# Middle stages rebuilt: context quantised under the first attention's end, statistics by tile, weight halves by GpSimd, up sums in the latent loop

**Profile.** One profiled execution on the slowest core, in us unless ns is written; L12 is line 12 of the kernel. 1 busy time (PEld: TensorE's weight loads), 2 busy tenths in 40 slices (PEclk: granted clock), 3 DMA queues, 4 the chain that ended last, 5 costly groups with the idle time before them and its releaser, 6 DMA issues.

```text
span 1507.6 us, 23079 instructions
## 1 busy us (share of the span) xinstructions
PE 1325.7 (88%) x7050; PEld 681.1 (45%) x7050; DVE 1060.1 (70%) x2033; ACT 696.1 (46%) x1694; POOL 671.8 (45%) x664
## 2 busy tenths in 40 slices
PE   4889799999999647668878998979999999999868
PEld 2444344444444223436655444535445455455444
DVE  3543788889889686758867333357888877888754
ACT  3221445445444232447778444445555555554321
POOL 2232567667665340013323432246665755655400
PEclk9999899999999976869999999989999999999989
DMA  6000476676675430500002000018777776777830
GB/s 238 28 29 27 91 147 128 145 151 130 144 153 112 81 105 1 223 0 2 0 1 112 28 28 28 0 32 180 146 150 159 147 168 135 156 169 144 149 64 28
DMA packets 380015, 149.30 MB, mean 99 GB/s; under 512 B 352122, under 2 KB 353786, under 8 KB 379443
## 3 DMA queue, kind: packets, MB, share of 16 engines
q1 hardware_dynamic: 378466, 147.96, 43.8%
q10 hardware_dynamic: 1488, 0.59, 0.1%
HBM read 63.58 MB, written 1.05 MB: 43 GB/s over the span
## 4 chain that ended last, share of the span: by engine, by line
PE 67%; DVE 13%; issue 9%; ACT 5%; POOL 4%; DMA 3%; DVEq 0%; ACTq 0%; SPq 0%; POOLq 0%
PE PS L634 13%; PE PS L635 13%; PE PS L636 13%; PE PS L833 9%; PE PS L848 6%; DVE arena L1691 3%; PE PS L854 2%; PE PS L651 2%; PE PS L876 2%; DVE arena L1675 2%; POOL arena L1359 2%; PE PS L799 1%; POOL arena L1430 1%; PE PS L682 1%; PE PS L954 1%
## 5 line engine op out<-in xcount | busy, mean ns | idle before, releaser
L634 PE MATMUL PS<-arena 128*128 128x512 f16 (+6 forms) x1164 | 432.5, 373 | 49.0 <-DVE arena L1833 16.0
L635 PE MATMUL PS<-arena 128*128 128x512 f16 (+6 forms) x1164 | 432.3, 373 | 0.0
L636 PE MATMUL PS<-arena 128*128 128x512 f16 (+6 forms) x1164 | 431.7, 372 | 0.0
L1430 POOL TENSOR_SCALAR arena<-arena 128x512 f16<-128x512 f32 (+1 forms) x256 | 280.6, 1096 | 178.8 <-DVE arena L1684 173.0
L1691 DVE SCALAR_TENSOR_TENSOR arena<-arena 128x512 f16<-128x512 f32 (+1 forms) x256 | 272.9, 1066 | 13.9 <-POOL arena L1430 13.2
L833 PE MATMUL PS<-arena 128*128 128x512 f16 x960 | 237.0, 379 | 5.8 <-DMA arena<-arena 5.5
L1211 ACT ACTIVATE arena<-PS,arena 128x768 f32<-128x768 f32 (+1 forms) x192 | 159.1, 829 | 169.5 <-DVE arena L1675 105.4
L1359 POOL TENSOR_TENSOR arena<-arena 128x512 f16<-128x512 f32 (+1 forms) x144 | 184.6, 1294 | 80.8 <-ACT arena L1114 45.7
L634 PEld LDWEIGHTS PS<-arena 128*128 128x128 f16 (+3 forms) x1164 | 116.8, 100 | 185.8 <-issue 52.6
L1675 DVE TENSOR_REDUCE arena<-PS 128x1 f32<-128x768 f32 (+1 forms) x192 | 165.1, 860 | 49.0 <-PE PS L636 48.2
L636 PEld LDWEIGHTS PS<-arena 128*128 128x128 f16 (+3 forms) x1164 | 116.4, 100 | 127.6 <-issue 13.0
(11 more groups left out here) (197 smaller groups left out, 1720.9 us busy)
## 6 DMA issues: line engine op xcount, KB each, us to landing
arena<-x_wq SPq DMA_DIRECT2D x16, 1024.0 KB, 6.0
arena<-x_wo SPq DMA_DIRECT2D x16, 1024.0 KB, 6.1
arena<-ctx SPq DMA_DIRECT2D x2, 2048.0 KB, 10.5
arena<-x_wk SPq DMA_DIRECT2D x2, 2048.0 KB, 12.3
arena<-x_wv SPq DMA_DIRECT2D x2, 2048.0 KB, 17.7
arena<-arena SPq DMA_TRANSPOSE x256, 3.7
arena<-f_up SPq DMA_DIRECT2D x1, 4096.0 KB, 14.5
arena<-f_down SPq DMA_DIRECT2D x1, 4096.0 KB, 25.0
```

What stands on the lines that cost most here:

```text
L634: pe.matmul(ps, lh, rh, start=first, stop=False)
L635: pe.matmul(ps, lh, rl, start=False, stop=False)
L636: return pe.matmul(ps, ll, rh, start=False, stop=last)
L1430: pool.tensor_scalar(m.split[:, h, 0, :], s.prob[:, prob_ring(a, k), :], inv[:, k % 4:k % 4 + 1], 1.0, ALU.mult, ALU.mult).then_inc(s.prob ...
```

**Old kernel.**

- median of 3 runs: 1508.2 us (1506.33 to 1513.43)
- the profiled execution: its time, its span: 1509.39 us, 1507.6 us
- granted clock, mean: 0.949
- busy PE, DVE, ACT, POOL: 88%, 70%, 46%, 45%
- chain that ended last: PE, DVE, issue, ACT, POOL, DMA: 67%, 13%, 9%, 5%, 4%, 3%

**Computes.**

```python
x = x + tanh(gx[0]) * rope_attention(ln(x), ctx, mask)            # 32 heads of 128
x = x + tanh(gf[0]) * (ln(x) @ dequant_fp4(packed, scales).T)     # fp16 weights
q1 = fake_quant(ln(x), s1, z1); q2 = fake_quant(ctx, s2, z2)      # (clip(round(v/s+z), 0, 255) - z) * s
x = x + tanh(gx[1]) * (q1 @ q2)
h = ln(x); gate = softmax(h @ Wg.T); thr = sigmoid(h @ Wt + bt) * 0.125
w = where(gate >= thr, gate - thr, 0); w = w / sum(w)             # 8 experts of rank 16
x = x + tanh(gf[1]) * (h @ Wb.T + b + 2 * sum_e w_e * (h @ A_e.T) @ B_e.T)
cq = ln(x) @ Wq_d; ckv = ctx @ Wkv_d                              # ranks 64 and 32, 16 heads
p = softmax((cq @ W_qk) . ckv / sqrt(32)); x = x + tanh(gx[2]) * (p @ (ckv @ Wv_u))
h = bitlinear(ln(x), w_up); x = x + tanh(gf[2]) * bitlinear(relu(h)**2, w_down)
# bitlinear: rows of the input in 8 bits by their maximum; weights clipped to [-1, 1] and
# rounded to {-1, 0, 1} times mean(abs(clipped weights)); both matrices are 2048 x 512
x = x + tanh(gx[3]) * rms_attention(ln(x), ctx, ln(x)); x = x + tanh(gf[3]) * top2_experts(ln(x))
```

**Change tried.** The context is loaded a tile at a time from the second body of the first attention on; POOL scales it in the last body, DVE clips it in the loop's tail, and POOL rounds and scales it back around the first norm. The input of the quantised product is normalised, quantised, transposed and multiplied tile by tile. The latents of the first context half are computed ahead of the second stage's products, those of the second half after the quantised product, and the low values after the expert product. PSUM is copied to SBUF by ACT for the expert weights, the latents and the low values, and POOL makes the low halves from these copies. A tile's norm statistics follow the update of that tile. The bias of the expert stage is added by POOL. The down matrix is loaded and summed first, and the up matrix is clipped, summed and given its limit inside the first body of the latent loop, where POOL rounds down first, then up. The core of the diff:

```diff
...
             def slot(i, n, first, units, tail):
+                if body_loads and not first and not tail and n == 2:
+                    body_loads(i)
...
+            def context_tile(i):
+                sp.wait_ge(S0.scored, 16 * i)
+                sp.dma_start(ctxq[:, i - 1, :], dram_rows(T["ctx"].rearrange("b s d -> (b s) d"))[:, i - 1, :])\
+                    .then_inc(ld_ctxq, 16)
...
-            turn_probabilities(sp, A0, M0, S0, weights0, packed_weights)
-            sp.wait_ge(x_done, XD[0])
...
-            sp.dma_start(ctxq, dram_rows(T["ctx"].rearrange("b s d -> (b s) d"))).then_inc(ld_ctxq, 16)
+            turn_probabilities(sp, A0, M0, S0, weights0, packed_weights, context_tile)
+            context_tile(NX)
+            for h in range(HG):
+                sp.wait_ge(landed[h], 16 * 4 * G)
             sp.dma_start(base1, dram_rows(T["f1_base"])).then_inc(ld_f1, 16)
-            sp.wait_ge(pad_ready, 1)
-            sp.dma_start(small1[:, 0, :], T["f1_A"].rearrange("e r d -> (e r) d")).then_inc(ld_f1, 16)
-            sp.dma_start(small1[0:E1, 1, :], T["f1_gate"]).then_inc(ld_f1, 16)
-            sp.dma_start(small1[E1:E1 + 1, 1, :], T["f1_thr"].rearrange("(a n) -> a n", a=1)).then_inc(ld_f1, 16)
+            sp.wait_ge(S0.valued, 4 * G)
             for n in range(NC):
...
+            sp.wait_ge(pad_ready, 1)
+            sp.dma_start(small1[:, 0, :], T["f1_A"].rearrange("e r d -> (e r) d")).then_inc(ld_f1, 16)
...
+            sp.wait_ge(x_done, XD[0])
+            sp.wait_ge(ld_a2, 16)
+            sp.dma_start(wvu[0:HD2], T["x2_wvu"]).then_inc(ld_a2, 16)
+            sp.dma_start(wqd, dram_rows(T["x2_wqd"])).then_inc(ld_a2, 16)
+            sp.dma_start(wqk[0:LQ2], T["x2_wqk"]).then_inc(ld_a2, 16)
+            sp.dma_start(down, dram_rows(T["f2_down"])).then_inc(ld_f2d, 16)
...
+            sp.wait_ge(wt_lo, lows(turns_of(3)[-1][0] + 1))
             sp.dma_start(up, dram_rows(T["f2_up"])).then_inc(ld_f2u, 16)
-            sp.dma_start(down, dram_rows(T["f2_down"])).then_inc(ld_f2d, 16)
...
+        def pe_quantised(pe):
+            def turn(t):
+                pe_turn(pe, NX + NT * 2 + t, xn[:, t, :], lambda: pe.wait_ge(xn_ready, NT * 2 + t + 1))
+            turn(0)
+            for t in range(NT):
+                if t + 1 < NT:
+                    turn(t + 1)
+                if t % QT == 0:
+                    pe.wait_ge(ctxq_hi, (t + QT) * NC // QT)
+                    pe.wait_ge(ctxq_lo, (t + QT) * NC // QT)
+                norm_parts(pe, 2, t)
+                for c in range(NC):
+                    last = three(pe, PS[:, t, :], [cols(h, c, t) for h in xT],
+                                 [h[:, t // QT * NC + c, :] for h in ctxqP], c == 0, c == NC - 1)
+                last.then_inc(y_mm, 1)
+                pe_weights(pe, 3, slice(5 + t, 6 + t))
...
             pe.wait_ge(x_done, XD[0])
             pe_weights(pe, 1)
+            pe_latents(pe, 0)
             pe_norm(pe, 1)
             all_weights(pe, 1)
             for t in range(NT):
                     pe.matmul(PS[:, t, :], cols(xT[0], c, t), w16T[:, c, :], start=c == 0, stop=False)
                     last = pe.matmul(PS[:, t, :], cols(xT[1], c, t), w16T[:, c, :], start=False, stop=c == NC - 1)
                 last.then_inc(y_mm, 1)
-            pe_latents(pe)
-            pe_low_values(pe)
-            pe.wait_ge(a2_ctx_lo, 16)
-            pe_norm(pe, 2)
-            pe.wait_ge(ctxq_hi, NX)
-            pe.wait_ge(ctxq_lo, NX)
-            for t in range(NT):
-                norm_parts(pe, 2, t)
-                for c in range(NC):
-                    last = three(pe, PS[:, t, :], [cols(h, c, t) for h in xT],
-                                 [h[:, t // QT * NC + c, :] for h in ctxqP], c == 0, c == NC - 1)
-                last.then_inc(y_mm, 1)
-            pe_weights(pe, 3)
+            pe.wait_ge(low_copied, 1)
+            pe_weights(pe, 3, slice(0, 5))
+            pe_quantised(pe)
+            pe_latents(pe, 1)
             pe_norm(pe, 3)
-            pe_small(pe, 3, small1T, 137)
-            for t in range(NT):
+            pe.wait_ge(low_copied, 2)
+            pe_small(pe, 3, small1T, 137, slice(0, 4))
+            all_weights(pe, 3, slice(4, 8))
+            for t in range(NT):
+                if t == NT - 1:
+                    pe.wait_ge(hw_ready, 1)
+                    for u in range(NT):
+                        last = pe.transpose(PS[:, BANK_T, u * P:(u + 1) * P], hw[:, u, :], ident)
+                    last.then_inc(hw_tp, 1)
                 for c in range(NC):
                     three(pe, PS[:, t, :], [cols(h, c, t) for h in xT], [h[:, c, :] for h in base1T], c == 0, False)
-            pe.wait_ge(hw_ready, 1)
-            for t in range(NT):
-                last = pe.transpose(PS[:, BANK_T, t * P:(t + 1) * P], hw[:, t, :], ident)
-            last.then_inc(hw_tp, 1)
+            all_weights(pe, 3)
             pe.wait_ge(hw_hi, 1)
             pe.wait_ge(hw_lo, 1)
             for t in range(NT):
                 three(pe, PS[:, t, :], [h[:, t * P:(t + 1) * P] for h in hwT], expB1T, False, True)\
                     .then_inc(y_mm, 1)
+            pe_low_values(pe)
             pe_low_rank(pe)
-            pe.wait_ge(ones_ready, 1)
-            pe.wait_ge(f2_abs, 8)
-            pe.matmul(PS[:, 7, 0:8], onesm, tern_part.rearrange("p a b -> p (a b)"), start=True, stop=True)\
-                .then_inc(f2_sum, 1)
+            pe.wait_ge(const_ready, 7)
+            pe_absolute(pe, 1)
             pe_attention(pe, A2, None, S2, low_rank_values, low_rank_scores)
...
+                if a is A2 and isinstance(i, int) and i == 0 and n % 3 == 2 and 4 <= n < 15:
+                    act_magnitude(act, n // 3 + 3, n // 3 + 4)
...
+        def act_latents_copy(act, b):
+            act.wait_ge(a2_mm, b + 1)
+            act.activation(low_src[:, 2 + b, :], PS[:, 6 + b, :], ACT.Copy).then_inc(low_copied, 1)
+        def act_latents(act, b):
+            act.wait_ge(low_copied, b + 1)
+            act.activation(cqT[b], low_src[:, 2 + b, :], ACT.Copy).then_inc(ck_hi, 1)
+            act.wait_ge(ck_hi, 5 * b + 1)
+            for j in range(4):
+                act.activation(Ck[0][:, j, b * SK:(b + 1) * SK], cqT[b], ACT.Identity, scale=rowmask[:, j:j + 1])\
+                    .then_inc(ck_hi, 1)
         def act_low_values(act):
             for t in range(NX):
                 act.wait_ge(a2_mm, 2 + t + 1)
-                act.activation(Vu[:, t, :, 0:HD2], PS[:, BANK_T + t % 4, :].rearrange("p (h d) -> p h d", d=HD2),
-                               ACT.Copy).then_inc(a2_hi, 1)
+                if t == NX - 1:
+                    act.wait_ge(vu_split, 2)
+                act.activation(low_slots[t], PS[:, LOW_BANKS[t], :], ACT.Copy).then_inc(low_copied, 1)
+        def act_context(act, b):
+            for n in range(b * NC, b * NC + NC):
+                act.wait_ge(ctxq_ready, 8 * b + 4 + n - b * NC + 1)
+                act.activation(ctxqP[0][:, n, :], ctxq[:, n, :], ACT.Copy).then_inc(ctxq_hi, 1)
...
             act_attention(act, A0, M0, S0, M0.PT, -1.0)
             act_weights(act, 1)
+            act_context(act, 0)
             act_norm(act, 1)
+            act_latents_copy(act, 0)
+            act_latents(act, 0)
+            act_context(act, 1)
             act_low_weights(act)
-            for n in range(NX):
-                act.wait_ge(ctxq_ready, n // 4 + 1)
-                act.activation(ctxqP[0][:, n, :], ctxq[:, n, :], ACT.Copy).then_inc(ctxq_hi, 1)
-            act_latents(act)
-            act_low_values(act)
-            act_norm(act, 2)
-            act_weights(act, 3)
+            act_weights(act, 3, slice(0, 5))
+            act_turned(act, NX + NT * 2, xT, 0)
+            for t in range(NT):
+                if t + 1 < NT:
+                    act_turned(act, NX + NT * 2 + t + 1, xT, (t + 1) * P)
+                act_weights(act, 3, slice(5 + t, 6 + t))
+            act_latents_copy(act, 1)
             act_norm(act, 3)
             act_small(act, sm1, 137)
             act.wait_ge(act_go, 1)
             act.activation(ge, gl, ACT.Exp).then_inc(act_did, 1)
             act.activation(gsum[:, 4, :], sm1[:, :, 136], ACT.Exp, bias=bthr, scale=-1.0).then_inc(act_did, 1)
+            act_latents(act, 1)
             act_magnitude(act, 0, 2)
             act.wait_ge(hw_tp, 1)
             act.activation(hwT[0], PS[:, BANK_T, :], ACT.Copy).then_inc(hw_hi, 1)
-            act_magnitude(act, 2, 8)
+            act_magnitude(act, 2, 4)
+            act_low_values(act)
             act_low_rank(act)
             act_attention(act, A2, None, S2, PT2, 1.0)
...
+        def pool_scale_up(pool, n):
+            pool.wait_ge(quant_ready, 1)
+            pool.wait_ge(ld_ctxq, 16 * max(NX - 1, n + 1))
+            c = ctxq[:, n, :]
+            pool.tensor_scalar(c, c, quant[:, 5:6], quant[:, 3:4], ALU.mult, ALU.add).then_inc(ctxq_scaled, 1)
...
```

(201 more changed lines are left out.)

216 lines of the change are left out of this document (108 added, 108 removed).

**Outcome.** Run time stayed within half a per cent, down by 0.32%.

| | before | after |
|---|---|---|
| median (10 runs each) | 1508.8 us (1502.78 to 1513.44) | 1504.72 us (1503.12 to 1505.94) |
| ratio after to before, 95% interval | | 0.9968 (0.9953 to 0.9982) |
| profiled execution: time, span | 1509.39, 1507.6 us | 1504.51, 1502.7 us |
| busy PE, DVE, ACT, POOL | 88%, 70%, 46%, 45% | 89%, 69%, 47%, 50% |
| start of the reciprocal root of norms 2, 3, 4, 5, 6, 7 | 524.5, 568.3, 604.0, 644.6, 777.3, 841.4 | 542.0, 560.6, 587.7, 626.2, 770.2, 834.6 |

The account below looks back on a forecast made before the run. It took 520 to 665 us as bound by a chain through DVE, ACT and PE, no engine full. Terms -28 +1 -7 +8 -2 -8 +4 +3 gave -29, about 1479 us; predicted 1478, range 1461 to 1496.

Parts of the forecast that it names:

- Loads and clips in the first attention's end: 3 us back: End of the first attention: the added loads and clips there were to cost 3 us.
- the statistics of that norm 2 us off: Norm after the first attention: statistics by tile were to save 2 us, as at each of four normalisations, 8 in all.
- 8 us in place of 36 between the packed product and the third norm: 28 off: From 541 to 576 us: only a residual with its statistics and the reciprocal root remain, 28 us saved.
- The quantised stage 1 us longer: Quantised stage, 25 us: each tile also passes through GpSimd, with less overlap between whole steps, more between tiles; 1 us more.
- the expert weights' turns 7 us off: Expert stage: weights turned earlier, so the gap of 6.08 us and part of the turns go; 7 us saved.
- the low values 8 us back, less 2: Behind the third product: 24 low-value matmuls, 15 us at low clock, partly hidden, cost 8 us; normalisation statistics save 2.
- 4 us back in the latent loop: First body of the latent loop: four clips and four absolute sums, 1.9 us each, were to cost 4 us.
- 2 us off at each of three later norms: Later normalisations: statistics taken by tile save 2 us each, part of 8 us over four norms.
- The slower outcome that I named: First attention's bodies each held 5 us by eight context loads, fourth normalisation delayed 10 by GpSimd: 1519 us; chance slower 0.03.

**Why the forecast of 1478 us was wrong.**

The measured 1504.7 us lie above the range of 1461 to 1496. The direction was right, and so was most of what the middle stages would save, but two terms of the sum were far too small, the first because an overlap that it rested on did not come.

The main cause: GpSimd's part of the context quantisation was not hidden under the end of the first attention, but stood between it and the next stage. It begins at 518 us, when the attention and its statistics are within 3 us of their end, and lasts until 542; the reciprocal root of the next norm is behind it in GpSimd's order, and DVE waited 22.1 us for that root. With the sixteen context operations and four token operations written so that each pairs an add with a multiply, and nothing else changed, the kernel took 1483.84 us, 20.9 us less. The second cause: the clips and absolute sums of the up matrix cost about 10 us in the latent loop. With them cut to 32 of 2048 columns, the rest of the matrix left out, the stretch from the fifth norm's root to the sixth took 133.5 us in place of 144.0 (the whole kernel 1489.65 us, in runs that spread over 9 us). With both edits the kernel took 1473.88 us, 10.0 less than with the first alone.

Step by step, by the start of each norm's root in the two traces (norm 2 opens the packed stage, 3 the quantised, 4 the expert, 5 the latent attention, 6 the ternary stage, 7 the last attention):

- *Loads and clips in the first attention's end: 3 us back, and the statistics of that norm 2 us off.* This is the step that failed most: 1 us later in all was forecast, and the root came 17.6 us later (524.5 to 542.0). I priced GpSimd's twelve context operations ahead of the root as hidden; eight took 1.92 us each (add, subtract) and four 2.1 us (subtract, multiply) for 512 columns. The loads did not hold the attention up: its last update came at 518.9 us, and at 520.5 before. With the root put first, it started at 520.6 us, 3.9 us earlier than before the change. But the last context tile's load, issued at 511.0 us behind the attention's DMA transposes, kept GpSimd idle for 6.4 us until 514.15. The rounding could still have begun only about 3 us earlier, as DVE's first clip ended at 515.0; an earlier load was not tried.
- *8 us in place of 36 between the packed product and the third norm: 28 off.* Right. It was 4.0 in place of 33.2 us from the last matmul of the product (ended at 557.6, and at 543.8 before) to that norm (561.6 and 577.0), 29.2 off; the 36 began at 541, where DVE took up the quantisation while the product still ran. The packed stage ahead of it, which the sum left out, took 15.6 in place of 19.4 us from its root. DVE's four normalising operations had taken 8.5 us there beside GpSimd's clearing of two tensors, work that the change does away with, and took 3.2.
- *The quantised stage 1 us longer; the expert weights' turns 7 us off; the low values 8 us back, less 2.* Nearly right as a sum: 0.9 us off from the third norm to the fourth root, 2.1 us off from there to the fifth, and 0.1 us more to the start of the latent loop, 3 us off in all where these terms add up to none. The terms one by one were not measured.
- *4 us back in the latent loop.* It was 12.5 us (109.8 to 122.3), the term that was mis-sized most after the first. I took 1.9 us for each of the eight operations, where only the sums on ACT take that and the clips on DVE take 1.2, and then charged the work by the free share of the engines. But the loop's tiles pass through PE, DVE and ACT in turn, and a clip or a sum delays the tile's peak or copy that waits behind it; the chain of waits runs through them. Besides, PE's product of the four sums stands ahead of the sixteenth tile's scores, and there PE stood still for 5.1 us until the last sum came. With clips and sums shortened that wait was 1.7 us, the granted clock was 1.00 from 660 us on in place of 0.88 and 0.76 until 688, and the stretch from the fifth root to the sixth took 10.5 us less. How the 10 us divide between delayed tiles, this wait and the lower clock stays open; whether the product could stand later was not tried.
- *2 us off at each of three later norms.* Right in size, from the last update to the root: 1.2 us off at the sixth (3.2 before, 2.0 after), and 1.8 us at the seventh and the eighth (4.0 and 2.2). Little of it reached the end: from the sixth root to the seventh it took 64.4 us in place of 64.1, and from there to the end 668.1 in place of 666.2. (All the pieces measured here add up to 4.8 us, and the two spans differ by 4.9.)

The slower outcome that I named, the first attention held up by context loads, did not come. (Its 1519 us do not add up either: eight times 5 us and 10 us on top of 1479 make 1529.) GpSimd as the brake was in that sentence, but at the latent attention's norm, by 10 us; it came at the packed stage's, by 17.6.

Two explanations fell. That only the place of the root in GpSimd's order cost: with the root ahead of the context work it started at 520.6 us, and yet the next root came at 562.6 in place of 560.6, since the same GpSimd work has to be done before that one; the kernel took 1501.02 us, and the 3.7 us of difference lie in the last attention. And that subtraction alone makes GpSimd slow: with an add in its place the scaling back did fall from 2.09 to 0.83 us, but add then add took 1.92 us, like add then subtract. Why these pairs are slow stays open. The spread of 663 to 668 us from the seventh root to the end was not traced to a cause. Nor was it tried whether the clips or the sums carry more of the loop's 10 us.

**What to carry to other kernels.**

Work is hidden only if it also ends in time. Add up, in its own program order, all that an engine must do between the last moment when it can start and the first instruction that another engine waits for, with a measured price for each form; here this sum was 24 us where the window was 3. Moving the awaited instruction forward is worth nothing when the sum up to the next awaited one stays the same. In a software-pipelined loop whose engines pass each tile on, price extra work by its full length, not by the free share of the engine: 12.4 us of clips and sums cost 10 to 12.5 here. Look, too, which engine needs the result first, and what stands behind that point in its order.

**What the runs showed of the hardware.**

- GpSimd's two-operation tensor-scalar on 128x512 f32 has two prices. With a multiply beside an add it took 0.62 us (two immediates), 0.70 (multiply by a column, add an immediate) and 0.83 us (two columns). Add then subtract and add then add took 1.92 us, subtract then multiply 2.09 to 2.13 us. From 521 to 541 us DVE was idle beside it, so DVE is not the reason. Only these pairs were run, and multiply then add with two columns also took up to 1.85 us with the other engines at work. The Trainium skill, in "GPSIMD Engine Reference", section "Engine selection", says that one-input elementwise work runs at roughly line rate there; the trace roughly agrees for the forms of 0.62 to 0.83 us (DVE took 0.55 us for a two-operation tensor-scalar of this shape) and disagrees for the others, which cost 2.3 to 3.4 times that.
- Its two-input subtraction of 128x512, f16 out, took 1.16 us. The Trainium skill, in "GPSIMD Engine Reference", section "Instruction dispatch", gives about 2.5 cycles per element as the floor for two inputs, by estimate 1.07 us for 512 columns at the 1.2 GHz that the page's section "Specifications" names; the trace agrees.
- The granted clock was 0.50, the lower level of 1.2 GHz, from 533 to 541 us, after PE had gone idle behind GpSimd's chain, and 1.00 from 576 to 586, where PE was busy for 10 of 10 us.
- DVE's four normalising operations on 128x512 f32 took 8.5 us while GpSimd cleared two 128x4096 f16 tensors beside them (7.0 us), 3.2 us beside GpSimd's scaling of the context, and 1.9 us with GpSimd idle. No run changed this alone.
